# The first group's mask laid down by TensorE, with a new opening and a new order of work, in a two-layer transformer kernel on 8 cores

## The diff under test

1. The mask of the first group's row tile (128 x 512) is written once more as bf16, -1e37 times the mask without the NaN part, into `mask_laid`. TensorE multiplies it with a bf16 identity into the four score banks (`lay_mask`), and the scores of group 0 accumulate on it. GpSimd adds no mask to the first four bias tiles, and VectorE's `add_max` waits for their loads alone. The NaN part is added to the reciprocal of the row sums in `divide`.
2. `measure_mask` becomes two stages, `measure_mask` and `spread_mask`, which the order places separately; the query bias is split ahead of the conditioning.
3. For the last unit, the two halves of the normalised rows are transposed into two banks, and ScalarE scales one half while VectorE scales the other (`keep_last_rows`).
4. `joint_max`, which only LATE has, takes two banks at once.
5. TensorE's warm-up matmuls at the very start go from 5 to 10 (EARLY) and from 11 to 14 (LATE).
6. Both lists of slots are new.

```diff
-    "measure_mask": [0, 66],
+    "measure_mask": [325, 820],
+    "spread_mask": [426, 898],
+    "lay_mask": [71],
-    "keep_k0": [52, 194],
+    "keep_k0": [44, 155],
...
-             EARLY_TIMES, [(n, "S0") for n in (2, 3, 2, 10, 3)], 5)
+             EARLY_TIMES, [(n, "S0") for n in (2, 3, 2, 10, 3)], 10, 1)
...
-    "measure_mask": [0, 66, 130],
+    "measure_mask": [414, 873, 1311],
+    "spread_mask": [440, 921, 1432],
+    "lay_mask": [79],
-    "keep_k0": [52, 318],
+    "keep_k0": [51, 268],
...
+            LATE_TIMES, [(5, "D"), (1, "D"), (1, "D"), (1, "D"), (2, "D"), (4, "D"), (2, "D"), (10, "D"), (3, "D")], 14, 1)
...
+                def lay_mask(g):
+
+                    if g:
+                        pe.wait_ge(s_drained, G * g)
+                    else:
+                        pe.wait_ge(h_ready_a, 2)
+                        pe.wait_ge(h_ready_v, 2)
+                        pe.wait_ge(laid_ready, 1)
+                    for j in range(G):
+                        pe.matmul(psS[:, j, :], ident_half[:, :], mask_laid[:, :], start=True, stop=False)
...
-                                  start=True, stop=True).then_inc(s_filled, 1)
+                                  start=g >= plan.laid, stop=True).then_inc(s_filled, 1)
...
+                dve.wait_ge(mask_in, 16)
+                if plan.laid:
+                    dve.tensor_scalar(mask_laid[:, :], mask_u8[:, 0, :], -BIG, None, ALU.mult).then_inc(laid_ready, 1)
                 measure_mask(0)
-                dve.wait_ge(bqk_in, 16)
-                split_query_bias(0, bqk0)
+                spread_mask(0)
...
                     if l == 0:
-                        dve.wait_ge(masked, plan.loads.index(n) + 1)
+                        if n < plan.laid * G:
+                            dve.wait_ge(tile_in[n], 16)
+                        else:
+                            dve.wait_ge(masked, plan.loads.index(n) + 1 - plan.laid * G)
...
+                def keep_last_rows():
+
+                    u = len(plan.units) - 1
+                    l = plan.units[u][0]
+                    wait_bank(dve, plan, "turn_rows", "2", u)
+                    dve.tensor_scalar(hT2[:, u % 2, 1, :], bank_at["S2"][:, 0:P], col(f"g2_{l}", 1), col(f"beta2_{l}", 1), ALU.mult, ALU.add).then_inc(last_rows, 1)
...
-                    for c in range(C):
+                    for c in range(1 if plan.is_last(which, i) else C):
                         ins = act.activation(dst[:, slot, c, :], bank[:, c * P:(c + 1) * P], ACT.Identity, scale=col(scale, c), bias=col(shift, c))
```

More of the change, by code:

```diff
@@ L69 @@
 N_ROW = sum(n for _, n in ROWS_OF)
-Part = namedtuple("Part", "units rounds joint times warm warm_up")
+Part = namedtuple("Part", "units rounds joint times warm warm_up laid")
 Round = namedtuple("Round", "u first width part final")
@@ L89 @@
[L89 to L94, removed]
@@ L134 @@
[L134 to L142, removed]
+    "project_k0": [0, 115],
+    "project_q0": [40, 53, 194],
@@ new lines @@
+    "keep_q0": [53, 75, 225],
+    "keep_k0": [44, 155],
+    "project_v0": [150, 267],
+    "keep_v0": [221, 311],
+    "condition_rows": [377],
+    "keep_condition": [618],
+    "modulate": [662, 1158, 1430],
+    "measure_mask": [325, 820],
+    "spread_mask": [426, 898],
+    "lay_mask": [71],
+    "scores": [92, 222, 326, 425, 519, 616, 711, 833, 959, 1065, 1226, 1381, 1564, 1619, 1716, 1804, 1898, 2000, 2117, 2254, 2350, 2433, 2520, 2635],
+    "values": [347, 485, 571, 665, 788, 880, 1045, 1144, 1303, 1485, 1627, 1696, 1864, 1940, 1993, 2063, 2212, 2311, 2368, 2509, 2619, 2749, 2798,
+               2868],
@@ new lines @@
+    "output": [760, 1257, 1766, 2189, 2712, 2945],
+    "add_output": [783, 1283, 1788, 2233, 2734, 2967],
+    "inv_std": [811, 1313, 1816, 2261, 2761, 2994, 1243, 1726, 2203],
+    "normalise": [843, 1337, 1835, 2295, 2773, 3006, 1264, 1764, 2214],
+    "after_norm": [891, 1394, 1857, 2305, 2783, 3016],
+    "turn_rows": [865, 1403, 1892, 2340, 2785, 3026, 1297, 1798, 2243],
+    "keep_rows": [874, 1412, 1901, 2361, 2798, 3035, 1306, 1807, 2252],
+    "inner": [901, 930, 990, 1016, 1430, 1456, 1506, 1533, 1950, 1973, 2016, 2038, 2385, 2409, 2458, 2482, 2822, 2849, 2886, 2909, 3048, 3071, 3093,
+              3116],
@@ new lines @@
+    "outer": [1099, 1125, 1165, 1194, 1573, 1599, 1649, 1677, 2076, 2098, 2131, 2153, 2576, 2600, 2653, 2677, 2987, 3009, 3031, 3133, 3170, 3191,
+              3213, 3235],
+    "add_inner_bias": [953, 1070, 1479, 1555, 1995, 2061, 2432, 2509, 2871, 2931, 3093, 3138],
+    "activate": [987, 1119, 1494, 1571, 2011, 2083, 2529, 2591, 2946, 2987, 3155, 3170],
+    "gate_inner": [1048, 1133, 1508, 1611, 2025, 2103, 2807, 3266, 3105, 3170, 3170, 3266],
+    "add_outer": [1216, 1699, 2175, 2699, 3155, 3257],
@@ L143 @@
+    "set_x1": [1253, 1871, 2839],
+    "project_qk": [1333, 1824, 2272],
+    "project_v": [1730, 1918, 2541],
+    "add_heads_bias": [1375, 1866, 2314],
+    "keep_v": [1752, 1940, 2563],
+    "store": [2710, 3167, 3269],
+    "keep_last_rows": [3035],
+    "ready_gelu": [2892],
+    "hold_warm": [2931, 2962, 3151, 3253, 3300],
+    "shifts_by_vector": [3, 14, 23, 33, 44, 50, 51, 52, 54, 56, 58, 59, 60, 62, 64, 67, 68, 72, 74, 76, 77, 80, 82, 85, 87, 88, 89, 90, 92, 94, 95],
 }
 LATE_TIMES = {
-    "project_k0": [0, 276],
@@ L212 @@
-    "ready_gelu": [3128],
-    "hold_warm": [3021, 3052, 3109, 3129, 3150, 3163, 3192, 3224, 3287],
-    "shifts_by_vector": [5, 7, 11, 19, 21, 23, 27, 34, 46, 47, 50, 54, 58, 62, 63, 64, 66, 70, 76, 77],
+    "project_k0": [0, 227],
+    "project_q0": [40, 53, 124],
+    "keep_q0": [53, 84, 164],
+    "keep_k0": [51, 268],
+    "project_v0": [159, 331],
+    "keep_v0": [318, 371],
+    "condition_rows": [455],
+    "keep_condition": [523],
+    "modulate": [555, 833, 1358, 1680],
+    "measure_mask": [414, 873, 1311],
@@ new lines @@
+    "spread_mask": [440, 921, 1432],
+    "lay_mask": [79],
+    "scores": [101, 196, 300, 422, 533, 638, 755, 883, 1002, 1123, 1266, 1394, 1508, 1616, 1852, 1962, 2326, 2417, 2600, 2711],
+    "values": [390, 501, 593, 660, 789, 970, 1063, 1145, 1295, 1431, 1596, 1695, 1892, 2031, 2145, 2298, 2476, 2738, 2855, 2904],
+    "keep_context": [415, 541, 618, 685, 813, 994, 1088, 1170, 1324, 1486, 1637, 1720, 1921, 2059, 2170, 2322, 2502, 2791, 2876, 2937],
+    "turn_context": [445, 564, 625, 692, 823, 1024, 1110, 1183, 1352, 1530, 1674, 1743, 1958, 2070, 2226, 2344, 2681, 2820, 2883, 2949],
@@ new lines @@
+    "load_tile": [232, 276, 289, 302, 336, 379, 393, 425, 460, 504, 536, 569, 582, 596, 628, 641, 695, 708, 727, 758, 791, 828, 841, 868, 919, 946,
+                  972, 1004, 1040, 1066, 1098, 1126, 1199, 1229, 1243, 1269, 1330, 1357, 1370, 1396],
+    "turn_channels": [709, 1212, 1771, 2368, 3074],
+    "keep_channels": [718, 1221, 1785, 2377, 3083],
+    "output": [727, 1238, 1798, 2386, 3092],
+    "add_output": [749, 1274, 1825, 2408, 3114],
+    "inv_std": [777, 1348, 1852, 2435, 3142, 1244, 1794, 2190, 2735],
@@ new lines @@
+    "add_inner_bias": [896, 1008, 1502, 1599, 1965, 2034, 2540, 2602, 3228, 3273],
+    "activate": [941, 1050, 1580, 1615, 1981, 2049, 2556, 2618, 3288, 3302],
+    "gate_inner": [986, 1125, 1612, 1637, 2008, 2063, 2570, 2638, 3302, 3398],
+    "add_outer": [1216, 1767, 2148, 2708, 3390],
+    "project_qk": [1325, 2167, 2258, 2795],
+    "project_v": [1366, 2200, 2347, 2885],
+    "add_heads_bias": [1348, 2190, 2300, 2820],
+    "keep_v": [1403, 2222, 2374, 2921],
+    "set_x1": [2176],
+    "keep_last_rows": [3172],
@@ new lines @@
+    "store": [3401],
+    "joint_scores": [2833],
+    "joint_max": [2860, 2893],
+    "joint_shift": [2891, 2916, 2932, 2959],
+    "joint_turn": [2921, 2940, 2954, 2979],
+    "joint_exponent": [2940, 2954, 2967, 2992],
+    "joint_values": [2963, 2987, 3008, 3029],
+    "joint_weights": [2928],
+    "joint_weigh": [2977],
+    "joint_rescale": [2985],
+    "joint_divide": [3049],
+    "ready_gelu": [3089],
+    "hold_warm": [3045, 3078, 3110, 3119, 3128, 3141, 3268, 3385, 3433],
+    "shifts_by_vector": [3, 7, 18, 31, 35, 47, 51, 57, 63, 66, 70, 71, 73, 76, 77, 78],
@@ L251, in __init__ @@
         self.vector_shifts = set(part.times["shifts_by_vector"])
-        self.units, self.rounds, self.joint, self.warm, self.warm_up = part.units, part.rounds, part.joint, part.warm, part.warm_up
+        self.units, self.rounds, self.joint, self.warm, self.warm_up, self.laid = part.units, part.rounds, part.joint, part.warm, part.warm_up, part.laid
         self.steps = [(r, h) for r in range(len(self.rounds)) for h in range(H)]
@@ L341, in former, with is_last @@
         return next(r for r, other in enumerate(self.rounds) if (other.u, other.part) == (u, part)) * NG + g % NG
+    def is_last(self, which, i):
+        return (which, i) == ("2", len(self.units) - 1)
     def contexts(self, u):
@@ L403, in two_layers @@
         later = sb("later", [P, S], BF16)
+        mask_laid = sb("mask_laid", [P, S], BF16)
```

(20 more changed lines are left out.)

160 lines of the change are left out of this document (55 added, 105 removed), and 48 rows, old and new, of tables (EARLY_TIMES, LATE_TIMES).

## What the kernel has to compute

```python
# layer 0
x = _ln(src) * (1.0 + scale) + shift
q, k, v = heads(x @ Wq + bq), heads(x @ Wk + bk), heads(x @ Wv + bv)
scores = jnp.einsum('bhqd,bhkd->bhqk', q / math.sqrt(HEAD_DIM), k)
scores = scores + attention_bias
scores = jnp.where(src_mask, -jnp.inf, scores.astype(jnp.float32))
probs = jax.nn.softmax(scores, axis=-1).astype(v.dtype)
x = x + (ctx @ Wo + bo)
h = _ln(x) * g2 + beta2
return x + _gelu2(h @ W1 + b1) @ W2 + b2
# layer 1: the same with a causal mask, exact GELU and no bias; then
return x + g * (x2 - x)
```

## Where the time went without the edit

| | before |
|---|---|
| time, median of 3 runs | 197.58 us (196.36 to 197.64) |
| profiled execution, its own time | 196.81 us |
| span of the slowest core (core 2, plan EARLY) | 195.0 us |
| spans of cores 0, 2, 4, 6 (EARLY) | 194.1, 195.0, 194.7, 194.5 us |
| spans of cores 1, 3, 5, 7 (LATE) | 192.1, 194.2, 194.6, 190.8 us |
| busy on core 2: TensorE, VectorE, ScalarE, GpSimd | 170.9, 126.6, 112.6, 81.8 us |
| share of TensorE in the chain that ended last, core 2 | 78% |
| two activations that scale the normalised last rows (L773, core 2) | 0.81 us |

### One profiled run, no edit

The page is one execution under the profiler, slowest core; times in us unless marked ns, Lnnn a source line. Parts: engine busy times, 40 slices in busy tenths (PEclk is TensorE's granted clock), DMA queues, the critical chain, the costliest instruction groups (busy, mean ns, idle before and its releaser), DMA issues.

```text
span 195.0 us, 4420 instructions; the slowest of 8 cores (190.8 to 195.0 us)
## 1 busy us (share of the span) xinstructions
PE 170.9 (88%) x1577; PEld 127.5 (65%) x1580; DVE 126.6 (65%) x402; ACT 112.6 (58%) x242; POOL 81.8 (42%) x96
## 2 busy tenths in 40 slices
PE   0219949999888999999999999999999998999994
PEld 0109727756555678777778767786767865785883
DVE  0065896888777758889775588677876863834030
ACT  0061526457777998778765445854665667852120
POOL 3011399739999599996600022000260000511500
PEclk9999997999999999999999999999999999999999
DMA  2999899999999996000000000000000000000000
GB/s 60 260 208 213 213 271 361 343 331 286 318 354 314 317 329 216 8 0 5 0 3 0 5 0 2 0 3 3 0 0 3 2 0 30 2 3 0 0 27 27
DMA packets 11013, 22.02 MB, mean 113 GB/s; under 512 B 1640, under 2 KB 3048, under 8 KB 10472
## 3 DMA queue, kind: packets, MB, share of 16 engines
q1 hardware_dynamic: 10848, 21.66, 37.3%
q10 hardware_dynamic: 136, 0.00, 0.0%
HBM read 21.26 MB, written 0.39 MB: 111 GB/s over the span
## 4 chain that ended last, share of the span: by engine, by line
PE 78%; ACT 8%; DVE 5%; issue 4%; ACTq 3%; DVEq 0%
PE psE L919 16%; PE psS L906 10%; PE psD L1023 10%; PE psM L939 9%; PE psD L1039 9%; PE psD L1052 3%; ACT prob L720 3%; ACTq L520 3%; PE psD L1000 2%; PE psS L886 2%; PE psS L1023 2%; ACT tiles L712 2%; PE psM L813 2%; PE psS L1039 2%; PE psD L1060 2%
## 5 line engine op out<-in xcount | busy, mean ns | idle before, releaser
L720 ACT ACTIVATE prob<-psE 128x512 f32<-128x512 f32 (+3 forms) x96 | 46.2, 490 | 28.8 <-PE psE L919 27.8
L620 POOL TENSOR_TENSOR tiles<-tiles,mask_neg 128x512 f32<-128x512 f32 x48 | 56.4, 1212 | 5.9 <-DVE mask_neg L1160 5.9
L919 PE MATMUL psE<-ident,tiles 128*128 128x128 f32 x288 | 47.4, 280 | 3.4 <-ACT tiles L712 2.0
L919 PEld LDWEIGHTS psE<-ident,tiles 128*128 128x128 f32 x288 | 33.1, 141 | 19.0 <-ACT prob L720 14.1
L712 ACT ACTIVATE tiles<-tiles,rmax 128x512 f32<-128x512 f32 (+3 forms) x66 | 40.4, 623 | 6.7 <-DVE rmax L1203 6.6
L1203 DVE CUSTOM_DVE_ANT_0 tiles<-psS,tiles 128x512 f32<-128x512 f32 x48 | 31.5, 684 | 7.9 <-PE psS L906 7.5
L635 POOL TENSOR_TENSOR rstd<-var_eps,neg_half 128x1 f32<-128x1 f32 x9 | 5.1, 566 | 74.3 <-DVE var_eps L1298 74.3
L906 PE MATMUL psS<-keys,queries 32*128 32x512 f32 (+3 forms) x192 | 22.3, 533 | 2.7 <-DVE keys L1172 2.7
L1203 DVE CUSTOM_DVE_ANT_0 tiles<-psS,later 128x128 f32<-128x128 f32 (+2 forms) x48 | 18.8, 419 | 5.7 <-PE psS L906 5.6
L1023 PE MATMUL psD<-hT,w 128*128 128x128 f32 x160 | 21.8, 279 | 0.1
L1039 PE MATMUL psD<-w,work 128*128 128x256 f32 x80 | 21.3, 390 | 0.2 <-DVE work L1330 0.2
(11 more groups left out here) (126 smaller groups left out, 211.7 us busy)
## 6 DMA issues: line engine op xcount, KB each, us to landing
tiles<-in_bias SPq DMA_DIRECT2D x48, 256.0 KB, 12.3
w<-in_w SPq DMA_DIRECT2D x4, 1024.0 KB, 15.2
rows<-in_rows SPq DMA_DIRECT2D x2, 384.0 KB, 11.2
res<-in_x SPq DMA_DIRECT2D x1, 512.0 KB, 5.9
queries<-in_wada SPq DMA_DIRECT2D x1, 512.0 KB, 7.6
work<-in_wqk SPq DMA_DIRECT2D x1, 512.0 KB, 8.3
wv<-in_wv SPq DMA_DIRECT2D x2, 256.0 KB, 8.9
wo<-in_wo SPq DMA_DIRECT2D x2, 256.0 KB, 12.4
```

The source lines that it names most:

```text
L620: pool.tensor_tensor(tiles[:, i % RING, :], tiles[:, i % RING, :], mask_neg[:, t, :], ALU.add).then_inc(masked, 1)
L720: act.activation(prob[:, g % PROBS, j, 0:w, :].rearrange("p k q -> p (k q)"), psE[:, n % 2, 0:w * P], ACT.Exp, scale=-1.0)\
L919: mm = pe.transpose(psE[:, n % 2, k * P:(k + 1) * P], tile[:, k * P:(k + 1) * P], ident[:, :])
```

## Timing with the edit

New time over old: 0.969, so faster.

The changed kernel takes 190.94 us (median of 4 runs, 190.21 to 192.22), against 197.31 us before (median of 4, 196.36 to 197.64). The ratio is 0.969 with a 95% interval of 0.962 to 0.976, so it is faster by 6.4 us or 3.1%. The profiled execution took 192.22 us. All medians and ratios here leave out the executions in which one die ran at a lower clock and over 1% behind the other, or which were over 1.5% above the fastest of their kernel.

What follows compares the result with a forecast made beforehand. TensorE was taken to set the pace, losing time in the opening; core 2's terms gave -2.5 us, core 5's -1.7 and about 1 us more, so 2.5 to 3 us gained: 197.58 - 2.8 = 194.8 us, range 192.3 to 197.6.

Steps and rivals of the forecast that it cites:

- The new order saves about 1 us more: Whole order of work, core 5's sum: the new order, also moving later tiles' masks from VectorE's opening, saves about 1 us.
- The idle time before the first scores goes: TensorE's opening: biased keys come earlier, so idle time goes, 2.69 us on core 2 and 3.2 us on core 5.
- the sum for core 2: Core 2, whole span: idle time, clock loss and laid matmuls, -2.7 - 0.9 + 1.1 = -2.5 us.
- Most of the clock loss of 0.9 us goes with the idle time: Core 2 behind the gap: granted clock 0.91 over 10 us loses about 0.9 us of work, most of it regained.
- The laid matmuls cost 1.1 us: TensorE, first group: four added bf16 matmuls of 512 columns cost 1.1 us; the group stops waiting for GpSimd.
- The longer warm-up costs odd cores 0.8 us: TensorE before the conditioning, core 5: three more warm-up matmuls, 1.3 us against 0.55 us of idle, lose 0.8 us.
- The last rows scaled by two engines give back 0.4 us on core 5: Core 5's tail: split last rows give back about 0.4 us, half of two activations' 0.81 us.
- The masks leave VectorE's opening: VectorE's opening: the new order also moves later tiles' masks out, within its saving of about 1 us.
- The strongest way to a slower end: Opening and later: added matmuls meet no slack, early start meets missing tiles, later gaps open; about 199.5 us, slower's chance 0.09.

## Afterwards

### Why the prediction missed

Forecast was a faster kernel at 194.8 us, with 192.3 to 197.6 us as the range. It took 190.94 us, faster by 6.4 us and not by 2.8 us.

**The main cause of the measured gain is the new order of work, not the laid mask, and the larger part of it acts behind the opening.** With both new lists put on the kernel before and nothing else changed, it took 193.28 us against 197.77 us, which is 4.5 of the 6.4 us. With the masks of the later row tiles put back to the front of VectorE's queue in that order, so that TensorE's idle time before the first scores came back, it took 194.74 us, still 3.0 us less than before. With the laid mask taken out of the changed kernel it took 191.32 us against 190.94 us with it (ratios to the kernel before of 0.965 and 0.969, intervals that overlap). The remaining 1.9 us or so between the order alone and the changed kernel (ratios of 0.979 and 0.969, intervals that overlap too) belong to the parts of the code together: the laid mask, the query bias split ahead of GpSimd's first add, mask writing as a stage of its own, last rows scaled by two engines, two banks at once in the joint maxima, longer warm-up. But for the laid mask they weren't tried one by one.

For the even cores, counted from their first transposes, the steps add up. They took 176.6 us before, or 174.9 us on the one that lost nothing to the clock. In the new order, with the idle time before the first scores still there, they took 170.6 us at the full clock; with that idle time gone, 170.6 us again; in the changed kernel 169.5 us. That is 1.7 us from the clock, 4.3 us from the order elsewhere, nothing from the idle time itself and 1.1 us from the code. The odd cores took 180.3 to 182.2 us before, 176.3 to 180.2 us in the new order with the masks early, 173.6 to 176.4 us with them later, and 171.4 to 175.1 us in the changed kernel.

Point by point:

- *The new order saves about 1 us more, beside what the opening gives.* **This is the step that failed.** Without any gain of the opening the order brought 3.0 us of the slowest core's time, 4.3 us on even cores. The term was put down as a remainder, though the profile of the kernel before showed where an order could win: TensorE waited 0.84 us in each of two groups on even cores (they went from 5.3 to 4.6 us each), 3.9 us in four places between 137 and 147 us on core 5 (1.15 us in two places after), and 12 warm-up matmuls filled most of a wait of 3.5 us near the end where useful products would fit. Only the last was measured by itself: with that tail alone on the even cores they ended 1.6 us sooner. The prediction looked closely at the first 40 us and took the rest, where TensorE is busy nearly all the time, as having nothing to give; but part of that busy time was matmuls that only hold the clock (4.6 us on core 4, 1.6 us after).
- *The idle time before the first scores goes, and its 2.7 us on core 2 (3.2 us on core 5) come off the time.* The first half is right, the second failed on even cores. TensorE goes to the first scores without idle time on all eight cores after, and the windows of 20 to 30 us on core 5 have 9.77 us of work instead of 6.83 us. But on even cores the time isn't won: in the new order TensorE waited 1.49 us for the biased keys with the masks early, and 1.55 us for normalised rows some 37 us later with the masks moved. In the old order, with the masks moved and no idle time before the scores, the even cores took 173.9 to 175.3 us, as before at the full clock (174.9 us). On odd cores moving the masks in the new order was worth about 3 us. It is in part luck that the sum for core 2 had the right sign: its largest term was worth nothing there, and the larger gains were left out.
- *Most of the clock loss of 0.9 us goes with the idle time.* Right, and it was larger: the 0.9 us came from the mean of 0.91 over 30 to 40 us alone. The stretch of 20 to 30 us had 0.92, so that TensorE ran 3.4 us at half clock and lost 1.7 us. After, no even core is at half clock behind its first scores; in return the clock was low around the first transposes on three of them (0.71 from 20 to 30 us on core 6).
- *The laid matmuls cost 1.1 us, and the first group no longer waits for GpSimd.* The cost is nearly right, 0.9 to 1.0 us. But there was no wait for GpSimd to save: without the laid mask the first mask add ends ahead of the scores, and the first maximum is released by TensorE.
- *The longer warm-up costs odd cores 0.8 us.* Not so on core 5: TensorE is idle for 0.57 us ahead of the conditioning as it was for 0.55 us before, and waits for VectorE. On core 1 it is 0.6 us at the most.
- *The last rows scaled by two engines give back 0.4 us on core 5.* Of the right size: from the transposes of these rows to the product that reads them it takes 1.16 us (174.96 to 176.12 us) instead of 1.40 us (182.72 to 184.12 us).
- *The masks leave VectorE's opening as part of the new order.* They help only together with the rest of it. With the masks put back early in the changed kernel the odd cores lost about 3 us and the even ones nothing. With the masks moved later in the old order the kernel took 202.99 us, 5.3 us longer: a mask then stood in front of a division on core 5, and TensorE waited 3.04 us for it.
- *The strongest way to a slower end, that the earlier start meets tiles which aren't there.* It met some, but at no cost. On six of the eight cores after, GpSimd waits for the load of the first tile that it adds to (until 21.14 us on core 5, where the mask was written by 16.9 us), and the DMA share is 1.01 from 30 to 40 us on core 6. Neither VectorE nor TensorE waits for a tile or for GpSimd's add up to 60 us.

The wait that the prediction named was there, and its cause, the masks ahead of the key bias, too. But the even cores' time came from elsewhere, from waits behind the opening that the prediction gave about 1 us in all.

### What to carry to other kernels

When a change carries a new order of work with it, list every wait of the limiting engine over the whole span, and the matmuls that only hold the clock, and price the order by them; a remainder of "about 1 us" hid 3 to 4 us. An idle time that an edit removes isn't won until the end of the span shows it: here 1.5 us of it came back 37 us later, when the work that had caused it stood in front of something else. Moving a single stage in an order placed as a whole says little about its worth: the same move gained 1 to 2 us in one order and cost 5.3 us in another. And take out the part that gives a change its name: here it was worth nothing that the runs could tell.

### What the runs showed of the hardware

**VectorE's mask write takes nearly three times as long while GpSimd adds.** The groups of VectorE's instructions on core 2 before, 14 to 50 us (xcount, busy us and mean ns, idle before):

```profile
L1160 DVE TENSOR_SCALAR mask_neg<-mask_u,mask_row 128x512 bf16<-128x512 uint8 x3 | 3.2, 1057 | 0.1
L1157 DVE TENSOR_REDUCE mask_row<-mask_u 128x1 f32<-128x512 uint8 x3 | 2.0, 673 | 0.0
...
L1151 DVE TENSOR_SCALAR bq_sub<-bqk,freq_sides 128x2 f32<-128x2 f32 x2 | 1.4, 722 | 0.0
L1159 DVE TENSOR_TENSOR mask_row<-mask_row 128x1 f32<-128x1 f32 x3 | 1.1, 373 | 0.1
```

and on core 4 after:

```profile
L1190 DVE TENSOR_REDUCE mask_row<-mask_u 128x1 f32<-128x512 uint8 x2 | 1.4, 677 | 0.0
...
L1196 DVE TENSOR_SCALAR mask_neg<-mask_u,mask_row 128x512 bf16<-128x512 uint8 x2 | 1.0, 482 | 0.0
...
L1184 DVE TENSOR_SCALAR bq_sub<-bqk,freq_sides 128x2 f32<-128x2 f32 x2 | 0.4, 222 | 0.0
...
L1192 DVE TENSOR_TENSOR mask_row<-mask_row 128x1 f32<-128x1 f32 x2 | 0.3, 159 | 0.1
```

The same mask write takes 1057 ns in the mean before and 482 ns after, the split of the query bias 722 and 222 ns, an operation on one column 373 and 159 ns, while the reduction stays at 673 and 677 ns. It isn't the mask alone: the normalised rows (128x256) are written in 0.41 us near the end of core 5 before, with GpSimd idle, and in 1.33 us at 63.91 us on core 4 after, while it adds. The timeline of core 2 before shows single ones:

```profile
21.97 0.48 DVE L1160 TENSOR_SCALAR mask_neg<-mask_u,mask_row 128x512 bf16<-128x512 uint8 x1
...
22.53 15.07 POOL L620 TENSOR_TENSOR tiles<-tiles,mask_neg 128x512 f32<-128x512 f32 x13 [5.90 <-DVE mask_neg L1160]
...
24.86 1.34 DVE L1160 TENSOR_SCALAR mask_neg<-mask_u,mask_row 128x512 bf16<-128x512 uint8 x1
...
29.64 0.68 DVE L1203 CUSTOM_DVE_ANT_0 tiles<-psS,tiles 128x512 f32<-128x512 f32 x1
```

The first write (0.48 us) ends as GpSimd starts, the second (1.34 us) runs while it adds. The maximum, which has one of its inputs in PSUM, takes 0.68 us with GpSimd busy, and 684 ns in the mean of all 48 of them, so it isn't slowed. The Trainium skill, page "SBUF — State Buffer", section "Who interferes with whom", says that VectorE and GpSimd share a port pair as an exclusive lock for a whole instruction, that `tensor_scalar`, in a mode that takes both ports, and a `tensor_tensor` with both inputs in SBUF can meet it, and that `tensor_reduce` on trn2 doesn't. The trace agrees: 0.48 to 1.34 us for the first, 159 to 373 ns for the second, 673 and 677 ns for the third.

The changed kernel mostly avoids it: on its even cores each of the three mask writes takes 0.48 to 0.52 us, on the odd ones the third of four takes 1.12 to 1.14 us. With the new order alone, where measuring and writing are one stage, the second and third of the even cores take 1.34 to 1.35 us, and TensorE waits 1.55 us for the normalised rows behind the third on core 6, against 0.31 us on core 4 of the changed kernel. That this brings the even cores' last 1.1 us is argued from these waits and wasn't measured by itself.

**More warm-up did not secure the clock.** In the three kernels with ten warm-up matmuls on even cores (the changed one, the one with nothing laid, the one with its masks early), 10 of 12 even cores fell to a granted clock of 0.5 at 14.3 to 19.6 us, around their first transposes. In the seven profiled executions with five, none of 28 did before 27 us. Whether the longer warm-up brought this isn't shown, since the three kernels share the other changes of the opening's code. It cost little where nothing else came with it: cores 0 and 2 of the changed kernel, at half clock for 6.8 us each, took 169.2 and 170.1 us from their transposes, core 4 at the full clock 169.5 us. Core 6, which took 171.8 us, stood idle for 1.75 us among its transposes, and that wait is most of the 2.3 us by which core 4 was sooner.
